# The second normalisation on ScalarE, with a bias column from VectorE, and new engine orders

**Trace summary.** The page is one execution under the profiler, slowest core; times in us unless marked ns, Lnnn a source line. Parts: engine busy times, 40 slices in busy tenths (PEclk is TensorE's granted clock), DMA queues, the critical chain, the costliest instruction groups (busy, mean ns, idle before and its releaser), DMA issues.

```text
span 712.9 us, 14876 instructions
## 1 busy us (share of the span) xinstructions
PE 666.2 (93%) x4578; PEld 575.2 (81%) x4578; DVE 638.3 (90%) x1698; ACT 554.9 (78%) x1321; POOL 509.1 (71%) x794
## 2 busy tenths in 40 slices
PE   5879999999999999999999999999999999999874
PEld 5757888888888888888888888888888888888662
DVE  2655999999999999999999999999999999999994
ACT  2545888888888888888888888988898888888653
POOL 4025877877887788878877787778777877888440
PEclk9778999999999999999999999999999999999996
DMA  7045454655546564555536574555646564555510
GB/s 193 22 120 126 127 150 128 165 139 146 131 118 155 130 177 129 147 128 148 157 99 161 129 191 128 132 131 129 161 123 166 129 161 128 139 132 120 150 52 16
DMA packets 169454, 94.68 MB, mean 133 GB/s; under 512 B 5536, under 2 KB 164896, under 8 KB 169248
## 3 DMA queue, kind: packets, MB, share of 16 engines
q1 hardware_dynamic: 169376, 93.73, 51.5%
HBM read 49.14 MB, written 44.56 MB: 131 GB/s over the span
## 4 chain that ended last, share of the span: by engine, by line
PE 55%; DVE 21%; POOL 12%; issue 7%; ACT 3%; DMA 1%; SPq 0%; DVEq 0%; POOLq 0%; ACTq 0%
PE score_ps L931 11%; PE free_ps L915 6%; POOL prob L402 5%; PE score_ps L953 4%; PE score_ps L957 4%; PE v_ps L893 4%; DVE prob L726 4%; PE score_ps L954 3%; POOL g_lo L395 3%; PE v_ps L895 3%; PE v_ps L894 3%; PE g_ps L839 3%; PE g_ps L840 3%; PE g_ps L841 3%; DVE rowsum L730 2%
## 5 line engine op out<-in xcount | busy, mean ns | idle before, releaser
L395 POOL TENSOR_TENSOR g_lo<-g_full,g_hi 128x308 fp32r<-128x308 f32 x240 | 191.2, 797 | 81.2 <-ACT g_full L503 79.9
L402 POOL TENSOR_TENSOR prob<-prob,rowrcp 128x924 f32<-128x924 f32 (+1 forms) x128 | 163.0, 1274 | 12.8 <-DVE rowrcp L735 12.8
L931 PE MATMUL score_ps<-vp,prob_t 128*128 128x128 f32 (+1 forms) x1280 | 154.6, 276 | 1.9 <-DVE prob L726 1.9
L931 PEld LDWEIGHTS score_ps<-vp,prob_t 128*128 128x128 f32 (+1 forms) x1280 | 148.9, 193 | 2.8 <-DVE prob L726 2.7
L479 ACT ACTIVATE g_hi<-g_ps 128x308 fp32r<-128x308 f32 x240 | 104.8, 437 | 15.7 <-PE g_ps L841 9.8
L511 ACT ACTIVATE vst<-v_ps 122x512 f32<-122x512 f32 (+1 forms) x160 | 99.4, 621 | 17.0 <-PE v_ps L895 15.1
L503 ACT ACTIVATE g_full<-g_ps 128x308 f32<-128x308 f32 x240 | 105.9, 441 | 0.0
L719 DVE TENSOR_REDUCE rowmax<-score_ps 128x12 f32<-128x924 f32 (+1 forms) x128 | 96.0, 792 | 10.5 <-PE score_ps L957 10.5
L730 DVE TENSOR_REDUCE rowsum<-prob 128x12 f32<-128x924 f32 (+1 forms) x128 | 95.2, 784 | 8.6 <-ACT prob L523 8.6
L538 ACT ACTIVATE ht<-free_ps 128x512 bf16<-128x512 bf16 x64 | 38.2, 597 | 83.1 <-PE free_ps L976 83.1
L726 DVE TENSOR_TENSOR prob<-score_ps,rowmax 128x924 f32<-128x924 f32 (+1 forms) x128 | 100.8, 789 | 0.0
(11 more groups left out here) (115 smaller groups left out, 1484.3 us busy)
## 6 DMA issues: line engine op xcount, KB each, us to landing
vp<-vp_dram SPq DMA_DIRECT2D x64, 576.0 KB, 5.2
vp_dram<-vst SPq DMA_DIRECT2D x64, 308.0 KB
vp_dram<-vst SPq DMA_DIRECT2D x32, 256.0 KB
vp_dram<-vst SPq DMA_DIRECT2D x32, 180.0 KB
x_in<-x_dram SPq DMA_DIRECT2D x16, 256.0 KB, 5.1
vp_dram<-vst SPq DMA_DIRECT2D x32, 128.0 KB
out_dram<-out_sb SPq DMA_DIRECT2D x16, 256.0 KB, 4.8
vp<-vp_dram SPq DMA_DIRECT2D x64, 40.0 KB, 5.2
```

The lines of the kernel that those rows point to most:

```text
L395: pool.tensor_tensor(lo, g_full[:, n % 2, :].rearrange("p (b k) -> p b k", b=GROUP), hi.bitcast(F32), ALU.subtract).then_inc(g_split, 1)
L402: pool.tensor_tensor(part, part, rowrcp[:, j % 2, h0:h1].unsqueeze(2) .broadcast_to([128, h1 - h0, KEYS]), ALU.mult).then_inc(p_ready, 1)
L931: last = pe.matmul(y_ps, prob_t[0:P_ROWS[c], c, :], vp[0:P_ROWS[c], s, c, :], start=(c == 0), stop=(c == P_CHUNKS - 1))
```

**Timings so far.**

| | before |
|---|---|
| median of 3 runs | 716.5 us (715.1 to 716.93) |
| profiled execution, its own time | 714.72 us |
| its span in the profile | 712.9 us |
| TensorE busy | 666.2 us (93%) |
| VectorE busy | 638.3 us (90%) |
| ScalarE busy | 554.9 us (78%) |
| GpSimd busy | 509.1 us (71%) |

**Task.**

```python
x = x + xattn(layernorm(x), ctx_768, Wq, Wk, Wv, Wo, bo)   # x: (64, 128, 128), ctx: (64, 77, 96), 16 heads of 64
x = x + ffn(layernorm(x), w_gate, w_up, w_down)            # hidden 512

def layernorm(x, eps=1e-05):
    m = mean(x, -1); v = var(x, -1)
    return (x - m) / sqrt(v + eps)

def act_quant(x):                                          # ahead of each of the three ternary products
    scale = 127.0 / clip(max(abs(x), -1), 1e-05)
    return clip(round(x * scale), -128, 127) / scale

def ffn(x, w_gate, w_up, w_down):
    gate = silu(act_quant(x) @ ternary(w_gate).T)
    up = act_quant(x) @ ternary(w_up).T
    return act_quant(gate * up) @ ternary(w_down).T
```

**Modification.** The second normalisation is `x * rstd + (-mean * rstd)`: VectorE computes the bias column `shift2`, and ScalarE applies the Identity function with a scale column and a bias column to the tile. The orders of the tasks within a step differ on GpSimd, ScalarE, VectorE and TensorE.

```diff
--- before.py
+++ after.py
@@ -136,6 +136,7 @@
         bst2 = sb("bst2", [128, 2, 6])
         mv2 = sb("mv2", [128, 2, 2])
         rstd2 = sb("rstd2", [128, 2])
+        shift2 = sb("shift2", [128, 2])
         x2n = sb("x2n", [128, DIM])
         xmax = sb("xmax", [128, 2])
         xstep = sb("xstep", [128, 2])
@@ -257,6 +258,7 @@
         xb_done = sem("xb_done")
         var2_done = sem("var2_done")
         rstd2_done = sem("rstd2_done")
+        shift2_done = sem("shift2_done")
         fdeq_done = sem("fdeq_done")
         hdeq_done = sem("hdeq_done")
         ddeq_done = sem("ddeq_done")
@@ -434,11 +436,11 @@
                             .then_inc(ddeq_done, 1)
                 second_rstd()
                 split_next_g(0)
+                hidden_scale()
+                split_next_g(1)
                 second_scales()
-                split_next_g(1)
-                hidden_scale()
+                probabilities(0, 0, 12)
                 split_next_g(2)
-                probabilities(0, 0, 12)
                 split_next_g(3)
                 probabilities(1, 12, HEADS)
                 if next_group(i):
@@ -526,6 +528,14 @@
                     if k == 2 and next_group(i) and next_group(i + GROUP):
                         act.wait_ge(v_ready, turn * V_FILLS + (12 if p == 0 else 20))
                         ctx_hi_part(g + 2, p, turn + 2)
+
+                def x2_norm():
+                    if runs(i - 2):
+                        act.wait_ge(shift2_done, i - 1)
+                        if runs(i - 3):
+                            act.wait_ge(x2r_done, i - 2)
+                        act.activation(x2n[:, :], x1[:, (j - 2) % GROUP, :], ACT.Identity, scale=rstd2[:, q:q + 1],
+                                       bias=shift2[:, q:q + 1]).then_inc(x2n_done, 1)
 
                 def copy_x2t():
                     if runs(i - 2):
@@ -563,6 +573,7 @@
                 copy_pt(1)
                 copy_next_g(1)
                 copy_pt(2)
+                x2_norm()
                 exp_scores(0, 0, 12)
                 copy_v(*fills[0]) if fills else None
                 exp_scores(1, 12, HEADS)
@@ -571,10 +582,10 @@
                 if has_next(i):
                     xt_lead(i + 1, xnt_ps, 1 - q)
                 copy_v(*fills[1]) if fills else None
+                ctx_ahead()
                 gate_tanh()
                 copy_next_g(3)
                 whole_h()
-                ctx_ahead()
                 for f, tv in fills[2:]:
                     copy_v(f, tv)
 
@@ -678,10 +689,10 @@
                     dve.sem_inc(bst_seen, 1)
                     dve.bn_aggr(mv2[:, r, :], bst2[:, r, :]).then_inc(mv2_done, 1)
 
-                def x2_norm():
+                def x2_shift():
                     dve.wait_ge(rstd2_done, i - 1)
-                    dve.tensor_scalar(x2n[:, :], x1[:, (j - 2) % GROUP, :], mv2[:, r, 0:1], rstd2[:, r:r + 1],
-                                      ALU.subtract, ALU.mult).then_inc(x2n_done, 1)
+                    dve.tensor_scalar(shift2[:, r:r + 1], mv2[:, r, 0:1], rstd2[:, r:r + 1], -1.0,
+                                      ALU.mult, ALU.mult).then_inc(shift2_done, 1)
 
                 def x2_max():
                     dve.wait_ge(x2n_done, i - 1)
@@ -760,17 +771,17 @@
                                                  x1[:, b % GROUP, :], ALU.mult, ALU.add).then_inc(down_added, 1)
 
                 hidden, second, scores = runs(i - 3), runs(i - 2), runs(i)
-                if i == 0:
-                    for c in range(HC):
-                        split_wp(c)
                 if second:
                     x2_stats()
-                if i < 2:
-                    ternary_weights(i + 1)
                 if hidden:
                     h_silu()
                 if second:
                     x2_mean()
+                if i == 0:
+                    for c in range(HC):
+                        split_wp(c)
+                if i < 2:
+                    ternary_weights(i + 1)
                 if hidden:
                     h_times_up()
                 if scores:
@@ -782,30 +793,28 @@
                 if hidden:
                     h_max()
                 if second:
-                    x2_norm()
+                    x2_shift()
+                if k in (1, 2) and next_group(i) and next_group(i + GROUP):
+                    stats_pair(g + 2, p, turn + 2, 2 * k - 2)
                 if scores:
                     s_shift(1)
-                if hidden:
-                    h_step()
                 if second:
                     x2_max()
                 if second:
                     x2_step()
                 if hidden:
-                    h_scale()
-                if k in (1, 2) and next_group(i) and next_group(i + GROUP):
-                    stats_pair(g + 2, p, turn + 2, 2 * k - 2)
+                    h_step()
                 if second:
                     x2_scale()
+                if hidden:
+                    h_scale()
+                if i == 0:
+                    stats_pair(1, 1, 1, 0)
+                    stats_pair(1, 1, 1, 2)
                 if second:
                     x2_round()
                 if scores:
                     s_sum(0, 0, 12)
-                if scores:
-                    s_sum(1, 12, HEADS)
-                if i == 0:
-                    stats_pair(1, 1, 1, 0)
-                    stats_pair(1, 1, 1, 2)
                 if scores:
                     s_reciprocal(0, 0, 12)
                 if hidden:
@@ -814,8 +823,10 @@
                 if has_next(i):
                     split_xt(i + 1, xnt_ps, 1 - q)
                 if scores:
+                    s_sum(1, 12, HEADS)
+                add_down()
+                if scores:
                     s_reciprocal(1, 12, HEADS)
-                add_down()
 
             steps(step)
 
@@ -1027,12 +1038,12 @@
                 transpose_p(2)
                 project()
                 make_next_g(2)
+                transpose_next_x()
                 transpose_x2()
-                transpose_next_x()
                 make_v(*fills[1]) if fills else None
                 make_down()
+                make_next_g(3)
                 make_gate()
-                make_next_g(3)
                 make_up()
                 for f, tv in fills[2:]:
                     make_v(f, tv)
```

**Effect.** Slower: a run takes 3.9% more time than it did.

The changed kernel takes 744.4 us (median of 4 runs, 742.7 to 747.0) against 716.7 us before: a ratio of 1.039, with a 95% interval of 1.035 to 1.043. It is 28 us slower, where 708 us had been forecast.

A forecast was written before the change was run, and what follows sets the result against it. TensorE was taken to bound the kernel, its idle time worth about 13 us. About 60% of that, 8 us, plus about 0.5 us in the last steps gave 716.5 - 8.5 = 708 us, 8 times in 10 within 702 to 714.5.

The forecast's parts named there:

- That TensorE bounds the kernel: Steady stretch: TensorE busy 97 to 98 us of 100; its idle for x2r (7.1 us) and xt_lo (4.0 us) is winnable.
- the 8.5 us that had been worked out: Whole kernel: about 8 us from TensorE's idle time in the steady part, and about 0.5 us in the last steps.
- 0.48 us less a step on VectorE: VectorE, each step: normalisation of 633 ns replaced by a single-column operation of 154 ns, twice TensorE's mean idle of 0.23 us.
- The first probabilities come earlier on GpSimd; its g_lo part is later, but has slack.: GpSimd's order within a step: first probabilities earlier, g_lo part later but with slack; no size given.
- ScalarE gets about 283 ns a step: ScalarE, each step: the normalisation adds about 283 ns, against 1.5 us of slack per step.
- VectorE fills that time: VectorE, during the extra crossing to ScalarE and back before x2r: it shifts the last four heads meanwhile; no size given.
- The strongest way to end slower: Crossing through ScalarE delays x2r, row sums, second probabilities; TensorE's transposes wait 0.1 us a step: 722 us; slower overall 0.08.

**Why the prediction was wrong.**

It forecast 708 us, 702 to 714.5; 744.4 us were measured, 28 us slower than before. The main cause is the place of one small call on GpSimd. hidden_scale, which waits for a value that VectorE makes just ahead of x2r, was put in front of a 0.79 us subtraction (g_lo). When the value was there, the subtraction started within 0.1 us of x2r, the rounding of the normalised tokens, an SBUF to SBUF tensor_scalar on VectorE. x2r was blocked until the subtraction was over: 919 ns instead of 355 ns in the mean, in every step, inside the chain that sets a step's length. With that call put behind the subtraction and second_scales ahead of it, as before the change, and nothing else, x2r took 286 ns and the kernel 709.4 us, 35 us less. With VectorE's order altered instead, so that x2r comes ahead of that value, x2r took 286 ns and the kernel 722.9 us: 21.5 of the 35 us come back with x2r unblocked, although GpSimd is then released later. That the other 13.5 us belong to this late release is likely, but not shown.

This is how such a collision looks: x2r's start is recorded 0.05 us ahead of the subtraction's, and it ends 0.08 us after the subtraction's end, 0.92 us long; where it starts 0.29 us ahead it takes 0.29 us. A reduce of 128x924 takes 1.1 us beside a subtraction and without one. The Trainium skill (page "SBUF — State Buffer", section "Who interferes with whom") says that VectorE and GpSimd share one pair of SBUF ports as an exclusive lock, which `tensor_scalar` can take in its faster mode and `tensor_reduce` can't, and that the loser is blocked for a whole instruction. The traces agree: 0.92 against 0.29 us for the one, no change for the other. The same section of the Trainium skill gives the pair to whoever issues first. By the recorded starts, here 0.05 us apart, it was the second that got it, so recorded starts so near each other don't tell who wins.

Point by point:

- That TensorE bounds the kernel, and that what is left to win is its idle time for x2r and xt_lo, 11.1 us in 500: right for the kernel before. In the kernel with the two calls exchanged, the wait for x2r is 0.0 us in 500 and TensorE is busy 99.2 us of 100; its step is 9.99 us against 10.13. Its gain over the kernel before, 715.7 to 709.4 us in runs made together, is 6.4 us, near the 8.5 us that had been worked out. The prediction was right about the room and wrong about the kernel that was to use it.
- "0.48 us less a step on VectorE", 633 ns of normalisation (x2n) against 154 ns for a single column: the step that failed. It left VectorE's other operations at their old cost without a reason, though GpSimd's order around them changed. x2r rose from 355 to 919 ns, and the three operations x2n or bias column, x2r and hidden rounding took 1554 ns after against 1610 before: 0.06 us less instead of 0.48. The block of x2r isn't x2n's block handed on. With all new orders and the normalisation back on VectorE, x2n took 715 ns and x2r 916, both held up; with the normalisation moved and the old orders kept, x2r took 359. It is a new collision, made by the place of hidden_scale. The 633 ns were not all work either: about 0.3 us, by x2r of the same shape, and the rest a wait for GpSimd's subtraction. With the calls exchanged the three sum to 916 ns: 206 + 286 + 424.
- "The first probabilities come earlier on GpSimd; its g_lo part is later, but has slack.": half right. That order costs nothing by itself (709.4 us with it, 709.2 without). But while the loop through x2r binds, it does cost: putting only the first probabilities back behind the third g_lo part gave 734.9 us. The same sentence said nothing of hidden_scale, the call that mattered; the diff shows it moved as plainly as the other.
- "ScalarE gets about 283 ns a step": it got 515 ns. The row taken for it was a copy with immediate operands, and this one reads two columns. The Trainium skill (page "ScalarE: Activation LUTs", section "What ACT_TABLE_LOAD costs") gives 186 ns and 0.833 ns per element with immediates, and 93 ns more for each column operand. An estimate from that page of the Trainium skill is 479 ns; the measured 515 is a little above it.
- "VectorE fills that time", the time of the crossing to ScalarE, with the shift of the last four heads: only in part. VectorE stood idle 22.4 us in 500 for ScalarE's result. With the calls exchanged it was 23.5 us, and cost TensorE nothing.
- The strongest way to end slower, the extra crossing to ScalarE and back, 722 us: not the cause here, since the kernel with the normalisation back on VectorE and all orders as changed took 745.2 us. But the move alone, in the orders before, took 737.4 us: VectorE then idles 39.8 us in 500 for ScalarE's result. The crossing is a danger of this size, and 0.08 was too small a chance for all ways to a slower kernel.

What stays open: which of the new orders on VectorE, ScalarE and TensorE takes away the loss of 20 us that the move has in the old ones; whether the move itself brings anything in the new ones, as they weren't run with the normalisation on VectorE and the two calls exchanged; and what the last 13.5 us consist of.

**What to carry to other kernels.**

When an operation's mean is well above that of its like (633 ns for x2n, against a median of 288 for x2r of the same shape), find out what ran beside it before counting it as a saving: the excess is a meeting of two engines and not the operation's own, and a changed order can lay such a meeting on another operation, as here on x2r. When an order changes on GpSimd, look at what each wait there releases, and which VectorE operation from SBUF to SBUF starts at that moment: the exchange of two calls, which moved the subtraction by 0.3 us, decided 35 us of 744. A wait on a small value in front of a long GpSimd operation is a start signal for that operation; it should fall where VectorE runs operations like the reduce here, which took 1.11 us beside the subtraction and 1.10 without it.

**What was unexpected of the hardware.**

- Of two operations whose starts are recorded 0.05 us apart, VectorE's 128x128 tensor_scalar and GpSimd's 0.79 us subtraction, the one recorded first waited for the whole of the other: 0.92 us instead of 0.29, in each of the 48 steps from 150 to 650 us.
- VectorE's 128x512 tensor_scalar whose start is recorded 0.17 us ahead of a GpSimd multiplication of 1.85 us (385.51 and 385.68 us in the changed kernel) went through in its usual 0.43 us.
- A 128x128 ScalarE Identity with a scale and a bias column takes 492 to 525 ns; a copy of the same shape from PSUM with immediates took 283 ns.
